# Local attention sums on column tiles: two query halves side by side instead of one 128-wide product, and an output projection of four small products

## The edit

The two halves of a query tile (64 queries each) now go to two column tiles of 64. `vd` has 64 columns for a block of keys instead of 128 (`LVW = 16` for a group: 8 values, a 1, zeros). Half j of the queries writes its sums to rows 64j to 64j+63 of the bank, 256 columns in all. Each half has three blocks of keys (the very first tile of a sequence has two in its first half): one that all its 64 queries use (256 columns) and two for 32 queries (128 columns). The products of the halves alternate. Five products become six, and the streamed columns 3 x 256 + 2 x 128 become 2 x 256 + 4 x 128. DVE transposes 256 columns instead of 512. The division writes the heads in the order (pair, group member, query block), which makes the second transpose come out as rows by half; the product with `wo` becomes four 64 x 64 products of 128 columns, on two tiles that lie on the diagonal of the array (rows and columns 0 to 63, and 64 to 127), two after each other on either. The result is written to the third quarter of the bank instead of the second. `wo` of the local layer comes arranged by halves, twice as large. The fill work's second buffer gets a memory of its own.

```diff
+HALVES, HALF = 2, 64
+LVW = HALF // GROUPS
...
+        def half_blocks(qt, j):
+
+            whole = [(4 * qt, 4 * KEYS), (4 * qt + 2, BANK + 8 * KEYS)][j]
+            ends = [[(4 * qt + 1, KEYS, BANK, 2 * KEYS, 0)] + ([(4 * qt - 1, 0, 0, KEYS, 0)] if qt else []),
+                    [(4 * qt + 1, 0, BANK, 2 * KEYS, KEYS), (4 * qt + 3, KEYS, 12 * KEYS, KEYS, 0)]][j]
+            return [(whole[0], 0, HALF, whole[1], HALF, 0)] + [(kb, at, KEYS, at_col, width, of) for kb, at, at_col, width, of in ends]
+
+        def local_sums(q):
+            return sums_bank(q).rearrange("p r q -> p (r q)")[:, 0:REP * HALF]
+
+        def y_place(q):
+            return sums_bank(q)[:, 1 + tiles[q][0], :]
...
-        fill_gated_to = [vd[0][:, 4 * n:4 * n + 4, :].rearrange("p m d -> p (m d)") for n in range(FILL_BUFFERS)]
-        fill_up_to = [vd[0][:, 4 * n:4 * n + 4, :].rearrange("p m d -> p (m d)") for n in range(FILL_BUFFERS, 2 * FILL_BUFFERS)]
+        fill_gated_to = [vd[0][:, 8 * n:8 * n + 8, :].rearrange("p m d -> p (m d)") for n in range(FILL_BUFFERS)]
+        fill_ups_to = sb("fill_ups_to", [P, FILL_BUFFERS, 4 * P])
+        fill_up_to = [fill_ups_to[:, n, :] for n in range(FILL_BUFFERS)]
...
+                if tiles[q][0]:
+                    dve.transpose(sums[:].rearrange("p r b v -> p (r b v)")[:, 0:REP * HALF], local_sums(q)).then_inc(sums_turned, 1)
+                    return
...
+                    dve.tensor_tensor(half_on, half_sums[:, :, :, 0:HD], half_rden.unsqueeze(3).to_broadcast([P, 2 * REP, 2, HD]),
+                                      ALU.mult).then_inc(heads_ready, 1)
...
                 if layer:
-                    blocks = key_blocks(qt)
-                    for m, (kb, at_query, width, at_col) in enumerate(blocks):
-                        last = pe.matmul(bank[:, :, at_query:at_query + width], vd[b % 2][:, kb, :],
-                                         probs_at(n, at_col, REP * width).rearrange("p (r q) -> p r q", r=REP),
-                                         start=m == 0, stop=m == len(blocks) - 1)
+                    blocks = [half_blocks(qt, j) for j in range(HALVES)]
+                    for m in range(max(len(of_half_j) for of_half_j in blocks)):
+                        for j in range(HALVES):
+                            if m >= len(blocks[j]):
+                                continue
+                            kb, at_query, width, at_col, wide, of = blocks[j][m]
+                            out = local_sums(q)[j * HALF:(j + 1) * HALF, REP * at_query:REP * (at_query + width)]
+                            last = pe.matmul(out.rearrange("p (b r q) -> p r b q", r=REP, q=KEYS), vd[b % 2][:, kb, :],
+                                             probs_at(n, at_col, REP * wide).rearrange("p (r q) -> p r q", r=REP)[:, :, of:of + width]
+                                             .rearrange("p r (b q) -> p r b q", q=KEYS), start=m == 0, stop=m == len(blocks[j]) - 1)
...
             def project_heads(q):
                 pe.wait_ge(heads_turned, q + 1)
+                if tiles[q][0]:
+                    turned_heads = ot[q % 2][:].rearrange("p (g q) -> p g q", g=2)
+                    for g in range(2):
+                        for j in range(HALVES):
+                            rows = slice(j * HALF, (j + 1) * HALF)
+                            last = pe.matmul(y_place(q)[rows, :], turned_heads[rows, g], st["wo"][1][rows, g * D:(g + 1) * D],
+                                             start=g == 0, stop=g == 1)
+                    last.then_inc(y_ready, 1)
+                    return
...
-            "wo": [sb(f"wo{n}", [P, D]) for n in range(2)],
+            "wo": [sb(f"wo{n}", [P, (1 + n) * D]) for n in range(2)],
...
-                vd=[both.enter_context(nc.sbuf_tensor(f"vd{p}", [P, BLOCKS_OF_KEYS, P], F32)) for p in range(2)])
+                vd=[both.enter_context(nc.sbuf_tensor(f"vd{p}", [P, BLOCKS_OF_KEYS, HALF], F32)) for p in range(2)])
```

More of the change, by code:

```diff
@@ L473, in attention_layers @@
         rden = sb("rden", [P, REP, P // VW])
+        half_sums = sums[:].rearrange("p r b v -> p (r b v)")[:, 0:REP * HALF].rearrange("p (m g v) -> p m g v", g=2, v=LVW)
+        half_rden = rden[:].rearrange("p r b -> p (r b)").rearrange("p (m g) -> p m g", g=2)
         on = sb("on", [P, P // VW, REP, HD])
+        half_on = on[:].rearrange("p b r d -> p (b r d)").rearrange("p (g m d) -> p m g d", g=2, d=HD)
         ot = [sb(f"ot{p}", [P, P]) for p in range(2)]
@@ L757, in set_block_ones @@
                 for g in range(GROUPS):
-                    pool.memset(vd[p][g * KEYS:(g + 1) * KEYS, :, g * VW + HD:g * VW + HD + 1], 1.0
+                    pool.memset(vd[p][g * KEYS:(g + 1) * KEYS, :, g * LVW + HD:g * LVW + HD + 1], 1.0
                                 ).then_inc(cleared, 1)
@@ L985, in move_values @@
                     rows = slice(g * KEYS, (g + 1) * KEYS)
-                    dve.tensor_copy(blocks[rows, :, :, g * VW:g * VW + HD],
+                    dve.tensor_copy(blocks[rows, :, :, g * LVW:g * LVW + HD],
                                     side_values(chunk)[rows, :, :, g * HD:(g + 1) * HD]).then_inc(values_out, 1)
@@ L1035, in heads_of @@
                 dve.wait_ge(sums_turned, q + 1)
-                dve.reciprocal(rden[:], sums[:, :, :, HD]).then_inc(inverses, 1)
+                if tiles[q][0]:
+                    dve.reciprocal(half_rden, half_sums[:, :, :, HD]).then_inc(inverses, 1)
+                else:
+                    dve.reciprocal(rden[:], sums[:, :, :, HD]).then_inc(inverses, 1)
                 dve.wait_ge(inverses, q + 1)
                 after(dve, heads_turned, q)
-                dve.tensor_tensor(on[:].rearrange("p b r d -> p r b d"), sums[:, :, :, 0:HD],
-                                  rden[:].unsqueeze(3).to_broadcast([P, REP, P // VW, HD]),
-                                  ALU.mult).then_inc(heads_ready, 1)
+                if tiles[q][0]:
+                    dve.tensor_tensor(half_on, half_sums[:, :, :, 0:HD], half_rden.unsqueeze(3).to_broadcast([P, 2 * REP, 2, HD]),
+                                      ALU.mult).then_inc(heads_ready, 1)
+                else:
+                    dve.tensor_tensor(on[:].rearrange("p b r d -> p r b d"), sums[:, :, :, 0:HD],
+                                      rden[:].unsqueeze(3).to_broadcast([P, REP, P // VW, HD]),
+                                      ALU.mult).then_inc(heads_ready, 1)
                 dve.wait_ge(heads_ready, q + 1)
@@ L1049, in add_tokens @@
                 tile = x[:, b * TPB + qt:b * TPB + qt + 1, :]
-                dve.tensor_tensor(tile, tile, sums_bank(q)[:, 1:2, :], ALU.add).then_inc(added, 1)
+                dve.tensor_tensor(tile, tile, y_place(q).unsqueeze(1), ALU.add).then_inc(added, 1)
             def band_of(n):
@@ L1941, in slices, with by_half @@
         return np.concatenate([shared[None], routed]).transpose(2, 0, 1)
+    def by_half(wo):
+        of_pair = wo.reshape(GROUPS // 2, 2, REP * HD, D).transpose(0, 2, 1, 3).reshape(HALF, 2 * D)
+        return np.concatenate([of_pair] * HALVES)
     down = np.concatenate([a["sd_w"][None], a["wd"]]).reshape(1 + EXPERTS, D, FF // P, P).transpose(3, 0, 2, 1)
@@ L1954 @@
         "g_kv_up": np.concatenate([a["g_k_up"], a["g_v_up"]], axis=1), "g_wo": a["g_wo"],
-        "l_wqkv": np.concatenate([by_turn(a["l_wq"]), a["l_wk"], a["l_wv"]], axis=1), "l_wo": a["l_wo"],
+        "l_wqkv": np.concatenate([by_turn(a["l_wq"]), a["l_wk"], a["l_wv"]], axis=1), "l_wo": by_half(a["l_wo"]),
         "cos_g": cos_g, "sin_g": sin_g, "cos_l": cos_l, "sin_l": sin_l,
```

## What the kernel has to compute

```
x = layernorm(x + attention(x));  x = layernorm(x + experts(x))        # x: 4 x 1024 x 128, float32

attention:
  x = x + global_latent_attn(rmsnorm(x))     # 16 heads of 8, 4 key/value groups, causal
  x = x + local_gqa_attn(rmsnorm(x))         # the same, mask: 0 <= i - j < 32
local_gqa_attn:
  q, k, v = x @ wq, x @ wk, x @ wv           # q: 16 heads, k and v: 4 groups
  q, k = qk_norm(rope(q)), qk_norm(rope(k))
  probs = softmax(q k^T / sqrt(8) under the mask);  return merge_heads(probs v) @ wo
experts: a shared expert and the best 2 of 8 routed experts for each token
```

## Where the time went without the edit

| | before |
|---|---|
| median of 3 runs | 779.87 us (776.88 to 781.53) |
| span of the profiled execution | 780.5 us |
| attention phase of it, with the set-up | 0 to about 592 us |
| expert phase | from about 592 us |
| PE busy | 630.5 us, 81% of the span |
| PE busy with L1258, the local sums | 64.9 us |
| PE busy with L1271, the projections of both layers | 31.7 us |

### Profiler output for the unedited kernel

One profiled execution on the slowest core, in us unless ns is written; L12 is line 12 of the kernel. 1 busy time (PEld: TensorE's weight loads), 2 busy tenths in 40 slices (PEclk: granted clock), 3 DMA queues, 4 the chain that ended last, 5 costly groups with the idle time before them and its releaser, 6 DMA issues. The chain is left out here.

```text
span 780.5 us, 12122 instructions
## 1 busy us (share of the span) xinstructions
PE 630.5 (81%) x3926; PEld 341.8 (44%) x3926; DVE 506.6 (65%) x1325; ACT 431.2 (55%) x589; POOL 374.4 (48%) x419
## 2 busy tenths in 40 slices
PE   2478888888998886899999686987877799999950
PEld 1223332243543233444324242445766566666750
DVE  2577764477985477798448867657855567434864
ACT  4457867775765774466756444753442444444433
POOL 5356434445523443344233277651476056777831
PEclk9999989999999998899958897999889999999985
DMA  9136646000000000000000001010004023335151
GB/s 275 48 112 223 223 140 212 25 1 1 0 3 1 1 0 14 4 12 14 15 0 1 1 26 38 28 37 1 1 17 115 8 77 88 96 94 167 68 179 54
DMA packets 38125, 47.22 MB, mean 60 GB/s; under 512 B 8960, under 2 KB 35232, under 8 KB 37408
## 3 DMA queue, kind: packets, MB, share of 16 engines
q1 hardware_dynamic: 26976, 35.10, 14.8%
q0 software_dynamic: 4352, 9.05, 3.4%
q10 hardware_dynamic: 6736, 2.30, 1.1%
HBM read 35.29 MB, written 28.98 MB: 82 GB/s over the span
## 5 line engine op out<-in xcount | busy, mean ns | idle before, releaser
L875 ACT ACTIVATE prob<-ps_s 128x1024 f32<-128x1024 f32 x320 | 309.1, 1024 | 170.9 <-PE ps_s L1227 119.1
L1264 PE MATMUL ps_v<-prob,va 128*32 128x512 f32 x1152 | 170.6, 677 | 7.0 <-POOL prob L765 6.3
L1227 PE MATMUL ps_s<-qs,ks 32*128 32x512 f16 x576 | 107.6, 412 | 32.4 <-ACT prob L875 29.3
L1030 DVE STREAM_TRANSPOSE sums<-ps_v 128x512 f32<-128x512 f32 x62 | 44.3, 714 | 86.1 <-PE ps_v L1264 45.0
L765 POOL TENSOR_SCALAR_AFFINE_SELECT prob<-prob 128x1024 f32<-128x1024 f32 x64 | 70.3, 1116 | 53.8 <-ACT prob L875 53.5
L1497 POOL DMA_INDIRECT y_rows<-y,to_row x72 | 69.7, 968 | 42.4 <-DVE y L1618 24.1
L1227 PEld LDWEIGHTS ps_s<-qs,ks 32*128 32x128 f16 x576 | 25.4, 92 | 147.3 <-ACT prob L875 100.6
L1258 PE MATMUL ps_v<-prob,vd 128*128 128x256 f32 (+1 forms) x292 | 64.9, 374 | 12.1 <-DVE marked L1050 11.8
L1530 ACT ACTIVATE gated<-ps_gu 128x512 f32<-128x512 f32 x46 | 27.5, 597 | 80.6 <-PE ps_gu L1725 65.7
L1725 PE MATMUL ps_gu<-weights,rows_t 128*128 x144 | 68.9, 601 | 0.5 <-ACT rows_t L1535 0.5
L1258 PEld LDWEIGHTS ps_v<-prob,vd 128*128 128x128 f32 x292 | 53.4, 207 | 25.5 <-DVE prob L1057 14.7
(11 more groups left out here) (228 smaller groups left out, 1047.6 us busy)
## 6 DMA issues: line engine op xcount, KB each, us to landing
x_rows<-in_blank SPq DMA_DIRECT2D x8, 2112.0 KB, 9.2
rows<-x_rows SPq DMA_DIRECT2D x72, 66.0 KB, 2.1
chosen_y<-y_rows SPq DMA_DIRECT2D x8, 512.0 KB, 5.2
weights<-in_weights SPq DMA_DIRECT2D x1, 3456.0 KB, 13.3
out<-result ACTq DMA_DIRECT2D x8, 256.0 KB, 2.2
marked<-in_hidden SPq DMA_DIRECT2D x3, 512.0 KB, 5.5
r_in<-in_hidden SPq DMA_DIRECT2D x6, 256.0 KB, 2.9
y_rows<-y,to_row POOLq DMA_INDIRECT x72
```

The costliest lines, as they stand in the source:

```text
L875: act.activation(probs_at(n, 0, SLOT_COLS), scores_at(n, 0, SLOT_COLS), ACT.Exp, scale=HD ** -0.5 / GAIN ** 2).then_inc(exped, 1)
L1030: dve.transpose(sums[:].rearrange("p r b v -> p (r b v)"), sums_bank(q).rearrange("p r q -> p (r q)")).then_inc(sums_turned, 1)
L1227: last = pe.matmul(scores_at(n, j * BANK, BANK).rearrange("p (r q) -> p r q", r=REP), ks[b % QUERY_BATCHES][rows, kt * P:(kt + 1) * P], qs ...
L1264: last = pe.matmul(bank[g * VW:(g + 1) * VW, :, :], va[b % VALUE_BATCHES][:, kt, g, :], probs_at(n + g // 2, g % 2 * BANK, BANK).rearrange ...
```

## Expected

PE's block of local sums was taken to bound most local tiles. Terms 17.1 - 3.3 + 1.9 + 0.6 + 1.5 - 1.8 = 16.0 us, off the 780.5 us span, gave 764 us; range for 8 in 10: 752 to 778 us.

## On the chip

The edit saved 3.1% of the run time.

The changed kernel takes 752.97 us (750.07 to 761.96, 4 runs) beside 780.7 us of the kernel before (776.88 to 783.04, 4 runs): a ratio of 0.9687, 95% interval 0.9637 to 0.9737. In a second session on one chip it was 757.02 us (6 runs) beside 777.82 (17 runs): 0.9755 (0.9689 to 0.9821). The ratio of the first session leaves out its longest execution, 761.96 us, as a slow one, while in the second three of six executions are about as long (760.11 to 763.33 us) and count. The forecast was 764 us, a gain of 16; the two sessions gave 28 and 21 us between medians, 24 and 19 by their ratios.

A forecast was written before the change was run, and what follows sets the result against it.

The forecast's parts named there:

- What bounds: Attention phase: around most local tiles everything waits for PE, so shortening its block of local sums shortens the path.
- The local sums: PE's block per local tile falls from 2.01 to 1.10 us with column tiles side by side: 17.1 us gained.
- The count of tiles by DVE's waits: DVE's waits before its transposes: 15 of 32 tiles give 0.91 us each, seven shorter waits 3.4 us in sum.
- The projection: Four products in place of one on PE take 0.71 us, 0.22 more; over 15 tiles 3.3 us lost.
- DVE and clearing: Shorter DVE transpose gives 1.9 us, plus 0.6 net at the last tiles; ACT's shorter clearing of `vd` gives 1.5 us.
- The sum without the clock: All gains and losses of the attention phase except the clock's: 17.8 us gained.
- The clock: Less PE work leaves more gaps, so the mean granted clock falls by 0.005: 1.8 us lost.
- The projection's products do not run one by one: Rival: both halves write one bank, so the projection's products run singly, 6.6 us more, 770.6 us; 12%.
- the 64-wide tiles do not run in line: Rival: the 64-wide column tiles of the local sums do not run side by side, 788 us; 8%.
- the clock did not take back 14.5 us: Rival: the mean clock falls by 0.04 and takes back most of the gain, 14.5 us, giving 776.6 us; 12%.
- More tiles giving than I counted: Rival: ten more local tiles give half the saving, 4.5 us, and clearing gives all: 758 us, or 753; 6%.

The follow-up runs named there:

- sums_twice: Changed kernel with every product of a local tile's sums issued twice, same result: 768.87 us, ratio 0.9901 to the kernel before.
- before_own_blocks: Kernel before with shorter local sums on the full array, each query taking only its own block of 32 keys: 767.44 us, ratio 0.9854.
- halves_in_turn: Changed kernel with the first half's three products issued ahead of the second's instead of alternating: 765.08 us, ratio 0.9877 to the kernel before.
- project_once: Changed kernel with one 128x128 product for a local tile's projection in place of four: 758.39 us, ratio 0.9753 to the kernel before.
- turn_512: Changed kernel with the transpose of a local tile's sums over all 512 columns again: 762.77 us, ratio 0.9815 to the kernel before.
- again: Changed kernel run once more, unaltered, in the second session: 757.02 us, ratio 0.9755 to the kernel before.
- after_clears_more: Changed kernel with the first 2048 columns of `vd` cleared twice by ACT at both clearings: 758.86 us, ratio 0.9769 to the kernel before.
- before_clears_more: Kernel before with the same additional ACT clearing of 1.9 us, twice: 776.39 us, ratio 1.0014 to the kernel before.

## Review

### Why the prediction was right, and where it was off

**What bounds.** PE's block of local sums held up DVE and ACT, as read from the earlier trace rows: sums_twice puts the block's length back and loses all of the cleared stretch that the change had won (395.4 us, before 394.7), and before_own_blocks shortens it alone and gains 16.7 us. These two show it, to the 2 us by which equal work spreads.

**The local sums.** 1.10 us forecast, 1.09 measured with all twelve records, and two column tiles of 64 in float32 run side by side. The count of tiles by DVE's waits gave 59% of the block's change; the experiments give 61% and 68%, and halves_in_turn, which no count foresaw, 43% of a smaller step. The term was 17.1 us; at 0.92 us a tile the first two make it 18 to 20.

**The projection.** 0.71 us forecast, 0.66 measured. By the Trainium skill's rule (TensorEngine Tiling (Array Packing), Restrictions and Gotchas), row tiles cannot reach one PSUM bank at the same time; here they write to different partitions of one bank together, and the block would have been 1.15 us if they could not. The measurement decides. The loss was 3.5 us in the forecast with the last tile's; project_once puts it at 3.4 to 4.3.

**DVE and clearing.** 445 ns forecast for the transpose, 444 measured; 2.7 us forecast, 4.0 by turn_512. The clearing gave 1.5 us in the forecast and nothing visible in the runs, which can't tell 1.5 us from nothing.

**The sum without the clock.** 17.8 us forecast; 18.2 us measured between the means of four cleared stretches each. The parts as measured, 18 to 20 less 4.3 plus 4.0, give 17.7 to 19.7 us, which holds it. So the mechanism and the sizes came out as forecast, within what single profiles can tell.

**The clock.** I took a loss of 1.8 us. The first pair of profiles shows a gain of 11.4 us, and a good part of it is a draw: 88.7 us at the lower clock turned into 75.1 in the same program. Over four profiles on each side the lower clock lasts 79.4 and 64.0 us, still 6.9 us of gain by halving PE's work in it (69.9 and 56.1 us); but the profiled execution is the fastest of six in again and of five in after_clears_more, and above the median in before_clears_more (778.18 beside 776.39 us), so these profiles lean to the favourable side. The gains by ratio in the two sessions with more executions, 19 us for again and 18 for after_clears_more, leave about 1 us for the clock beside 18.2, and their intervals, 13 to 24 us, allow it 5 or 6 us either way. So the clock's part on the average can't be told from nothing, nor from the loss that I took. That the first session's median came out 11 us below the forecast is then in the main the luck of its few executions, and nothing that I foresaw. The direction that I gave is seen where the work on PE changes by as much alone (sums_twice 0.927, before_own_blocks 0.901); why the changed kernel, with 31 us less of busy PE, some 20 of them less work and the rest the clock of that execution, keeps 0.911 is not settled. Nor is what sets a single pattern: edits that move no work move it.

**The rivals.** The projection's products do not run one by one, the 64-wide tiles do not run in line, and the clock did not take back 14.5 us. More tiles giving than I counted is true by a little. The medians' 21 and 28 us are above the 18.2 us of the cleared stretch, and the smaller sample, four runs each, has the larger gap; after_clears_more, the changed kernel with a clearing that cost nothing visible, lies 17.6 us below the kernel before in the third session.

### What to carry to other kernels

If a product uses only part of its output rows for each query or token, try splitting the queries over column tiles and alternating the tiles in PE's list: here, in float32, that took a block from 2.01 to 1.09 us, and issued one tile after the other it lost half of that again (1.57 us). What it is worth is read from how long the engines behind it wait for that block, tile by tile, with the block's shortening as the cap. Before a difference of two profiles is explained, take the time at the lower clock out of both, profile each kernel twice, and see where the profiled execution lies among the others: here the clock alone was 11 of 29 us in the first pair.

### What was not expected of the hardware

- The granted clock can stay at its lower level while PE works. In the kernel before it was 0.50 for 17 us with PE busy for 16.02 of them:

```profile
400.09:417.15 17.06, 16.02 (x70) 0.50 0.01 1
```

Within it PE is busy without a gap for 10.6 us, and the clock stays at 0.50:

```profile
401.60:412.20 10.60, 10.60 (x48) 0.50 0.00 1
```

- The same program draws different patterns: 88.75 and 75.12 us at the lower clock in two profiles of the kernel before, with spans of 780.5 and 775.4 us.
- A second column tile starts late if its products stand behind the first tile's in the list: 0.49 us late behind three products of 256, 128 and 128 columns, and at once if they alternate.
